# Where the attention probabilities are normalized in the last five steps of a decoder layer

## The chip, the cores and the metric

The kernel runs on one core of a Trainium2 chip. The metric is the time on the device of one execution, in microseconds (us); the time before is the median of three runs. Engines are named as the profile names them: PE is TensorE's matrix products and PEld its weight loads, DVE is VectorE, ACT is ScalarE, POOL is GpSimd, SP is the queue that issues most of the transfers.

## What is computed

One decoder layer on 64 sequences of 64 tokens with 128 features, float32. A state-space mixer comes first, then a cross attention, then a mixture of 32 experts with four chosen per token; each is followed by a layer norm. What matters here is the attention:

```
x, lat = layer_norm(ctx), layer_norm(latents)
q = lat @ Wq;  k, v = split(concat([x, lat]) @ Wkv)       # 16 heads of 64
dots = einsum('bhid,bhjd->bhij', q, k) * scale
attn = softmax(dots, axis=-1)
out = einsum('bhij,bhjd->bhid', attn, v) @ Wout
x = layernorm(latents + out)
logits = x @ router_w.T + router_bias                     # top 4 of 32 experts
```

The softmax is made as max, exp(x - max) with its row sums, reciprocal of the sums, product of the exponentials with the reciprocal. The last of these is the row normalization that the change is about.

## The kernel before

**Phases.** `setup_phase` (to L195) prepares weights. `mixer_phase` (L198 to L567) makes the state-space part. `back_phase` (L598 to L1840) makes the attention, the routing, the experts, the shared expert and the last norm. Each engine has its own program, in which its instructions stand in order; they meet at semaphores only.

**The attention** handles four sequences per step, 16 steps (k = 0 to 15, `AS`), after a lead-in step k = -1. A step has eight slots (s = 0 to 7) and starts eight units. A unit is one sequence and half of the heads: a 128 x 512 block of probabilities, in four pieces of 128 columns. The work is software-pipelined by hand. In slot s every engine does, for different units:

- PE (`step`, L1005): scores of unit s+2 into psS (L1024), values of unit s into psO (L1032), one query piece of the next step (L878, `query`), the transpose of unit s+1's normalized probabilities (L1058), two heads' share of the output projection (L996, `project`). In slot 0 also the transposes of the next step's kv rows (L1066); in slots 2, 4 and 5 small products for the router and the step's result (L967, L975, L1002).
- DVE (`step`, L1593): negated row maximum of unit s+2 (nmx, L1611); low part of the attention output of unit s-1 (oT_lo, L1617); copy of the transposed probabilities of unit s+1 (pT, L1639); reciprocal of the row sums of unit s+2 (rec, L1654). Besides: low part of the latents in slot 1 (L1599), statistics for the norm of the context in slots 1 and 2 (L1622, L1625), low part and logits of the router in slots 3 and 4 (L1451, L1458, L1460), in slot 5 the residual sum, the top 4 and, behind the reciprocal, their one-hot form (hot, L1478) and mask (L1482), in slot 6 statistics for the step's norm (L1579, L1583), and at the end of slot 7 that norm, two operations of 128 x 128 (x2s, L1591).
- ACT (`step`, L1223): four exponentials of unit s+2 with their row sums (probs, L1236), copy of the query piece (L882), high part of the output of unit s (L1250); in slots 4 and 5 the normalization of the context rows of two steps on (kvn, L841).
- POOL (`step`, L1385): first what `around` (L1410) gives it, then the product of unit s+2's exponentials with the reciprocals (pnorm, L1393). `around` has the norm's scales in slot 3 (L825 to L832), the multiplication of the context rows by the gain in slot 6 (kvn, L1416; it waits for ACT's rows), in slot 7 the root for x2s (`spread`, L1406 and L1408, waits for L1583) and the addition of the shift (kvtok, L1422; it waits for the value products of the step). Gain, shift and scales are there up to step 13.

**Sending rows.** From step 11 on POOL also sends rows of the first half of the tokens to their experts: `some` (L1376) issues indirect transfers (L573, `scatter`), 2, 2, 2, 1, 2, 2, 1 and 0 in the eight slots, behind that slot's product. 64 are to be sent; the rest is sent after step 15 (L1426), then 64 for the second half (L1427 to L1430), as soon as DVE has written their places (L1544). The expert steps follow when these have landed.

**Waits around the product.** On POOL it waits for the reciprocal (`s_rc`) and for the transpose of the unit that last used its buffer (`s_T`). PE's transpose waits for it (`s_pn`), ACT's exponentials and DVE's reciprocal of the next unit but one do as well. Both buffers of the pair (`pr`, `pn`) are float32 of 128 x 4 x 128 in SBUF.

`steady` (L733) runs steps -1, 0 and 1, then three rounds of a loop of two steps, then steps 8 to 15 written out; only in written-out steps is `k` a number of the program.

Of the kernel before, what the change touches and what calls it, by code (L numbers as in the profile page):

```python
# [13 lines left out]
ALU = mybir.AluOpType  # L14
AX = mybir.AxisListType

P = 128
# [27 lines left out]
def at_least(eng, sem, n):  # L45

    if not (isinstance(n, int) and n <= 0):
        eng.wait_ge(sem, n)
# [549 lines left out]
def back_phase(nc, ctx, t, w, ctx_in, xall, xs_rows, y_rows, out, bank, sems, rest, base):  # L598
# [10 lines left out]
    NSH = TILES // G4  # L609
    LATE = range(SH0, GT // G4)  # L610
    LAST = AS * UNITS
    ctx_rows = ctx_in.rearrange("(k i j) q d -> j k q i d", k=AS, j=2)
    xs_g = [r.rearrange("(g i p) d -> g p i d", i=G4, p=P) for r in xs_rows]
    y_g = [r.rearrange("(g i p) d -> g p i d", i=G4, p=P) for r in y_rows]
# [21 lines left out]
    pr, pn = ([a.at(f"{n}{j}", [P, 4, P], two + 4096 * i + 2048 * j) for j in range(2)] for i, n in enumerate(("probs", "pnorm")))  # L636
# [21 lines left out]
    rec = [a.sb(f"rec{j}", [P, 4]) for j in range(2)]  # L658
# [91 lines left out]
    def routed(k):  # L750

        return not isinstance(k, int) or k >= 2
# [146 lines left out]
    def sync(sp):  # L899
        def weights(half):  # L900
            e = slice(E // 2 * half, E // 2 * (half + 1))
            sp.dma_start(w3[:, e, 0:P], w["gate_w"][:, e, :]).then_inc(s_wt, 16)
            sp.dma_start(w3[:, e, P:2 * P], w["up_w"][:, e, :]).then_inc(s_wt, 16)
            sp.dma_start(w3[:, e, 2 * P:3 * P], w["down_w"][:, e, :]).then_inc(s_wt, 16)
# [6 lines left out]
        weights(0)  # L911
        sp.wait_ge(s_O, LAST)
        weights(1)

        sp.wait_ge(s_Np, LAST)
        sp.wait_ge(s_sc[0], 16 * TOPK * GT)
# [43 lines left out]
    def tensor(pe):  # L960
        def route_x(k, front):
            if front is not None:
                pe.wait_ge(s_ll, k + 2 if front else AS)
                pe.wait_ge(s_kvT, k + 2 if front else AS)
            pe.wait_ge(s_x2s, 2 * (k - 1))
            for i in range(2):
                last = pe.transpose(psX[:, i * P:i * P + P], x2s[:, i, :], t["ident"][:, :])  # L967
            last.then_inc(s_rt, 1)
# [21 lines left out]
        def project(hd):  # L990

            for j in range(2):
                nh, nl = t["n_hi"][:, hd + j, :], t["n_lo"][:, hd + j, :]
                o_hi, o_lo = (o[:, hd + j, :, :].rearrange("p b q -> p (b q)") for o in (oh, ol))
                for m, (l, r) in enumerate(((nh, o_hi), (nh, o_lo), (nl, o_hi))):
                    last = pe.matmul(psN[:, 0:AT], l, r, start=(hd + j == 0 and m == 0), stop=(hd + j == HEADS - 1 and m == 2))  # L996
            last.then_inc(s_Np, 1)

        def finish(bank):

            for i in range(2):
                last = pe.transpose(bank[:, i * P:i * P + P], res[:, i * P:i * P + P], t["ident"][:, :])  # L1002
            last.then_inc(s_fp, 1)
# [84 lines left out]
        def turn(q):  # L1088
            pe.wait_ge(s_x2c, 2 * q + 2)
            at_least(pe, s_xl, q)  # L1090
            if q == 0:
                pe.wait_ge(s_q, LAST)
            if q == SH0:
# [69 lines left out]
        route_x(AS, False)  # L1163
        pe.wait_ge(s_ol, LAST)
        project(8)
# [5 lines left out]
        pe.wait_ge(s_res, AS)  # L1171
        pe.wait_ge(s_ptc, LAST)
        finish(psT)
# [35 lines left out]
    def scalar(act):  # L1209
# [112 lines left out]
        route_h(AS)  # L1322
        act.wait_ge(s_Np, LAST)
        act.activation(res[:, :], psN[:, 0:AT], ACT.Copy).then_inc(s_res, 1)
# [25 lines left out]
    def gpsimd(pl):  # L1350
# [34 lines left out]
        def step(k, par, first=0):  # L1385
            prep, front, core, tail = active(k)
            for s in range(first, UNITS):
                around(k, par, s)
                n, p2, u, there = unit(k, par, s + 2)
                if there:  # L1390
                    pl.wait_ge(s_rc, n + 1)
                    at_least(pl, s_T, n - 1)
                    pl.tensor_tensor(pn[u % 2][:, :, :], pr[u % 2][:, :, :],  # L1393
                                     rec[u % 2][:, :].rearrange("p (c o) -> p c o", o=1).broadcast_to([P, 4, P]), ALU.mult).then_inc(s_pn, 1)
                if isinstance(k, int) and 11 <= k < AS:
                    some((2, 2, 2, 1, 2, 2, 1, 0)[s])
                if isinstance(k, int) and k == 10 and s >= 4:
                    meet(s - 4)
                if isinstance(k, int) and (k, s) in ((-1, 6), (0, 1)):
                    rest["row_scales"](pl, MS + k + 1)  # L1400
                if isinstance(k, int) and (k, s) == (0, 4):
                    constants()
# [43 lines left out]
    def vector(dve):  # L1446
# [146 lines left out]
        def step(k, par, first=0):  # L1593
            prep, front, core, tail = active(k)
            for s in range(first, UNITS):
# [9 lines left out]
                n, p2, u, there = unit(k, par, s + 2)  # L1605
# [7 lines left out]
                n, p2, u, there = unit(k, par, s - 1)  # L1613
# [21 lines left out]
                n, p2, u, there = unit(k, par, s + 1)  # L1635
# [14 lines left out]
                n, p2, u, there = unit(k, par, s + 2)  # L1650
                if there:
                    dve.wait_ge(s_P, n * 4 + 4)
                    at_least(dve, s_pn, n - 1)
                    dve.reciprocal(rec[u % 2][:, :], sm[u % 2][:, :]).then_inc(s_rc, 1)  # L1654
                if s == 5 and routed(k):
                    route_hot(k)
                if s == 7 and tail:
# [293 lines left out]
```

## Time and profile before

| | us |
|---|---|
| median of three runs | 1028.63 (1028.4 to 1028.79) |
| the profiled execution | 1029.24 |
| its span on the core | 1027.4 |
| DVE busy in the span | 717.0 (70%) |
| PE busy | 895.9 (87%) |
| ACT busy | 620.9 (60%) |
| POOL busy | 493.1 (48%) |

The span is the time from the first to the last instruction of the profiled execution; around it lie 1.8 us. "Busy" counts instructions at work, not waits at semaphores. PE is shown busy by a model of when pipelined products end, so its share is no measure of full use. In a timeline each line gives start, duration, engine, line of the kernel, operation, output and inputs; the bracket at the end gives the idle time ahead of the instruction and what ended it. Consecutive instructions of an engine overlap by up to 0.1 us in such rows. Several instructions of one kind can be merged in a row ("x2"), with their joint duration.

### The profile page before, as it was taken

How to read it: one execution, taken by the hardware profiler on the slowest of the kernel's cores; microseconds unless marked ns; L12 is line 12 of the kernel's file. 1: busy time of each engine (PE TensorE's matmuls, PEld its weight loads, DVE VectorE, ACT ScalarE, POOL GpSimd, SP SyncE). 2: the span in 40 equal slices, each digit the busy share in tenths (PEclk: the TensorE clock that was granted, in tenths of full speed). 3: DMA queues.
4: the chain of work that ended last, by engine and by line, in shares of the span. 5: the costliest groups of instructions: out<-in, count | busy, mean ns of one | idle time of the engine just before them, and what ended most of it. 6: DMA issues, size and time to landing. Idle time of an engine off the chain costs nothing.

```text
span 1027.4 us, 19677 instructions
## 1 busy us (share of the span) xinstructions
PE 895.9 (87%) x5992; PEld 753.6 (73%) x5992; DVE 717.0 (70%) x1757; ACT 620.9 (60%) x1799; POOL 493.1 (48%) x573
## 2 busy tenths in 40 slices
PE   3729999789999999999999899999879979999970
PEld 3416666578888788887887778777669969987860
DVE  3328899946667777677777877767787536785568
ACT  3628888658777677776777667766435535543310
POOL 1000100536433444334443778776557757777772
PEclk9779999989999999999999999999999989999995
DMA  6790010000000000000000032000447757872222
GB/s 201 249 353 22 10 31 1 12 11 11 11 1 12 10 10 10 0 10 11 12 11 2 24 106 78 24 24 27 131 120 216 222 174 191 218 185 52 52 76 76
DMA packets 86918, 77.07 MB, mean 75 GB/s; under 512 B 8768, under 2 KB 76736, under 8 KB 85952
## 3 DMA queue, kind: packets, MB, share of 16 engines
q1 hardware_dynamic: 78656, 59.43, 19.3%
q0 software_dynamic: 8192, 16.79, 5.8%
q8 instruction: 34, 0.56, 0.2%
q14 instruction: 36, 0.29, 0.1%
HBM read 38.44 MB, written 35.65 MB: 72 GB/s over the span
## 4 chain that ended last, share of the span: by engine, by line
PE 46%; POOL 14%; DVE 12%; issue 11%; ACT 9%; SPq 4%; DMA 1%; DVEq 0%; ACTq 0%; POOLq 0%
POOL xs_rows L573 9%; PE PZ L1032 6%; PE PB L878 6%; PE PA L1024 6%; PE PU L996 5%; PE PB L1058 4%; SPq L268 3%; POOL pnorm L1393 3%; PE PB L1117 2%; PE PA L1137 2%; PE PZ L1137 2%; PE PZ L1109 2%; PE PU L1147 2%; PE PA L1109 2%; ACT probs L1236 2%
## 5 line engine op out<-in xcount | busy, mean ns | idle before, releaser
L1236 ACT ACTIVATE probs<-PA,nmx 128x128 f32<-128x128 f32 x512 | 181.6, 368 | 152.6 <-DVE nmx L1611 152.2
L1393 POOL TENSOR_TENSOR pnorm<-probs,rec 128x512 f32<-128x512 f32 x128 | 134.2, 1048 | 229.9 <-DVE rec L1654 229.5
L579 POOL DMA_INDIRECT got<-y_rows,rows x128 | 125.0, 977 | 45.5 <-issue 37.5
L573 POOL DMA_INDIRECT xs_rows<-xall,rows x128 | 126.5, 989 | 42.2 <-issue 33.7
L1032 PE MATMUL PZ<-pT,kvtok 128*128 128x512 f32 x256 | 133.0, 601 | 13.1 <-DVE pT L1639 13.0
L878 PE MATMUL PB<-lat_hi,m_parts 128*128 128x256 f32 x492 | 139.5, 346 | 4.6 <-DVE lat_lo L1599 4.3
L1024 PE MATMUL PA<-kvT,qT 128*128 128x128 f32 x1024 | 134.8, 275 | 0.0
L1639 DVE COPY pT<-PB 128x512 f32<-128x512 f32 x128 | 88.2, 689 | 58.5 <-PE PB L1058 57.6
L1024 PEld LDWEIGHTS PA<-kvT,qT 128*128 128x128 f32 x1024 | 125.3, 191 | 0.5 <-issue 0.5
L996 PE MATMUL PU<-oT_hi,n_parts 128*128 128x256 f32 x512 | 122.4, 302 | 1.1 <-DVE oT_lo L1617 1.0
L1611 DVE TENSOR_REDUCE nmx<-PA 128x4 f32<-128x512 f32 x128 | 87.6, 684 | 50.3 <-PE PA L1024 50.1
L878 PEld LDWEIGHTS PB<-lat_hi,m_parts 128*128 128x128 f32 x492 | 84.2, 188 | 31.8 <-issue 19.6
L1236 ACT ACTIVATION_READ_ACCUMULATOR probs<-PA,nmx 128x1 f32 x512 | 104.8, 205 | 0.0
L996 PEld LDWEIGHTS PU<-oT_hi,n_parts 128*128 128x128 f32 x512 | 87.6, 189 | 2.7 <-DVE oT_lo L1617 2.2
L1617 DVE TENSOR_TENSOR oT_lo<-PZ,oT_hi 128x512 fp32r<-128x512 f32 x127 | 86.5, 681 | 0.7 <-ACT oT_hi L1250 0.2
L1058 PE MATMUL PB<-ident,pnorm 128*128 128x128 f32 x512 | 77.7, 274 | 5.8 <-POOL pnorm L1393 5.7
L1250 ACT ACTIVATE oT_hi<-PZ 128x512 fp32r<-128x512 f32 x128 | 79.2, 619 | 4.9 <-PE PZ L1032 4.9
L1137 PE MATMUL PA<-x,w_now 128*128 128x128 f32 x384 | 75.7, 279 | 0.3 <-DVE w_now L1717 0.3
L1137 PE MATMUL PZ<-x,w_now 128*128 128x128 f32 x384 | 75.3, 278 | 0.0
L882 ACT ACTIVATE qT<-PB 128x512 f32<-128x512 f32 x123 | 75.1, 611 | 0.0
L996 PE MATMUL PU<-oT_lo,n_parts 128*128 128x256 f32 x256 | 71.9, 281 | 0.0
L878 PE MATMUL PB<-lat_lo,m_parts 128*128 128x256 f32 x246 | 69.0, 280 | 0.0
(250 smaller groups left out, 2006.5 us busy)
## 6 DMA issues: line engine op xcount, KB each, us to landing
xs_rows<-zero_rows SPq DMA_DIRECT2D x24, 512.0 KB, 5.6
xj<-xs_rows SPq DMA_DIRECT2D x48, 256.0 KB
y_rows<-yj SPq DMA_DIRECT2D x48, 256.0 KB, 2.4
xin<-in_x_dram SPq DMA_DIRECT2D x8, 256.0 KB, 4.2
raw<-in_ctx_dram SPq DMA_DIRECT2D x32, 64.0 KB, 2.3
raw<-xall SPq DMA_DIRECT2D x32, 64.0 KB, 2.1
xs_rows<-xall,rows POOLq DMA_INDIRECT x128
w<-in_L_ffn_gate_w_dram SPq DMA_DIRECT2D x2, 1024.0 KB, 6.4
```

Source lines behind the costliest of these rows:

```text
L573: pl.indirect_dma_start(xs_rows[g][:, :], bass.IndirectOffsetOnAxis(ap=rows[:, k, i:i + 1], axis=0), xall[:, i, :], None).then_inc(s_sc[g] ...
L579: pl.indirect_dma_start(got[:, i % GT * TOPK + k, :], None, y_rows[:, :], bass.IndirectOffsetOnAxis(ap=rows[:, k, i:i + 1], axis=0)).then_ ...
L878: last = pe.matmul(dst[:, j * AT:j * AT + AT], l, r, start=(m == 0), stop=(m == 2))
L996: last = pe.matmul(psN[:, 0:AT], l, r, start=(hd + j == 0 and m == 0), stop=(hd + j == HEADS - 1 and m == 2))
L1024: last = pe.matmul(psS[u % 2][:, c * P:c * P + P], qT[g][:, b, 2 * c:2 * c + 2, :].rearrange("p h q -> p (h q)"), kvT[p2][:, b * P:b * P + ...
L1032: pe.matmul(psO[u % 2][:, :], kvtok[p2][:, u % AB, :], pt[u % 2][:, :], start=True, stop=True).then_inc(s_O, 1)
L1058: last = pe.transpose(psT[:, c * P:c * P + P], pn[u % 2][:, c, :], t["ident"][:, :])
L1137: last = pe.matmul(dst[j % 2][:, i * P:i * P + P], ws[j * G4 + i][:, lo:lo + P], x4[j % 2][:, i * P:i * P + P], start=True, stop=True)
L1236: act.activation(pr[u % 2][:, c, :], psS[u % 2][:, c * P:c * P + P], ACT.Exp, bias=nmx[u % 2][:, c:c + 1], accum_out=sm[u % 2][:, c:c + 1] ...
L1393: pl.tensor_tensor(pn[u % 2][:, :, :], pr[u % 2][:, :, :], rec[u % 2][:, :].rearrange("p (c o) -> p c o", o=1).broadcast_to([P, 4, P]), AL ...
L1611: dve.tensor_reduce(nmx[u % 2][:, :], psS[u % 2][:, :].rearrange("p (c m) -> p c m", m=P), AX.X, ALU.max, negate=True).then_inc(s_mx, 1)
L1639: dve.tensor_copy(pt[u % 2][:, :], psT[:, :]).then_inc(s_ptc, 1)
```

## The change

In the written-out steps from 11 on (`BUSY = 11`), the product of the exponentials with the reciprocals is issued by VectorE, directly behind the reciprocal of the same unit, and no longer by GpSimd. Operands, buffers and semaphores are the same. All else is unchanged, the sending of rows on GpSimd included.

```diff
     LAST = AS * UNITS
+    BUSY = 11
...
             for s in range(first, UNITS):
                 around(k, par, s)
                 n, p2, u, there = unit(k, par, s + 2)
-                if there:
+                if there and not (isinstance(k, int) and k >= BUSY):
                     pl.wait_ge(s_rc, n + 1)
                     at_least(pl, s_T, n - 1)
                     pl.tensor_tensor(pn[u % 2][:, :, :], pr[u % 2][:, :, :],
...
                     dve.wait_ge(s_P, n * 4 + 4)
                     at_least(dve, s_pn, n - 1)
                     dve.reciprocal(rec[u % 2][:, :], sm[u % 2][:, :]).then_inc(s_rc, 1)
+                if there and isinstance(k, int) and k >= BUSY:
+                    dve.wait_ge(s_rc, n + 1)
+                    at_least(dve, s_T, n - 1)
+                    dve.tensor_tensor(pn[u % 2][:, :, :], pr[u % 2][:, :, :],
+                                      rec[u % 2][:, :].rearrange("p (c o) -> p c o", o=1).broadcast_to([P, 4, P]), ALU.mult).then_inc(s_pn, 1)
                 if s == 5 and routed(k):
                     route_hot(k)
```

## Rows read from the trace of the kernel before

**Rows 1.** The page: the chain that ended last, share of the span by engine.
```profile
PE 46%; POOL 14%; DVE 12%; issue 11%; ACT 9%; SPq 4%; DMA 1%; DVEq 0%; ACTq 0%; POOLq 0%
```

**Rows 2.** Busy time in steps 8, 11 to 14, 15: stretch, length, engines (instructions), clock, DMA.
```profile
475.58:507.28 31.70, 30.75 (x222) 26.29 (x220) 23.45 (x62) 23.00 (x89) 13.35 (x16) 1.00 0.04 10
576.19:610.13 33.94, 31.46 (x220) 26.35 (x220) 25.98 (x70) 23.00 (x89) 26.54 (x29) 1.00 0.13 36
610.13:643.52 33.39, 31.46 (x220) 26.35 (x220) 24.20 (x62) 23.01 (x89) 25.24 (x28) 1.00 0.38 116
643.52:676.91 33.39, 31.44 (x220) 26.34 (x220) 24.18 (x62) 23.00 (x89) 25.22 (x28) 1.00 0.07 25
676.91:708.90 31.99, 30.55 (x216) 25.86 (x217) 22.32 (x54) 21.49 (x85) 21.13 (x22) 1.00 0.08 26
708.90:735.72 26.82, 22.82 (x146) 17.18 (x144) 19.94 (x49) 14.96 (x62) 19.09 (x20) 1.00 0.13 36
```

**Rows 3.** Timeline of VectorE in step 12: slot 1, slots 5 to 7, next slot 0.
```profile
614.19 0.42 DVE L1599 TENSOR_TENSOR lat_lo<-PU,lat_hi 128x256 fp32r<-128x256 f32 x1 [1.63 <-ACT kvT L1255]
...
629.48 0.69 DVE L1611 TENSOR_REDUCE nmx<-PA 128x4 f32<-128x512 f32 x1 [0.31 <-PE PA L1024]
...
633.04 0.16 DVE L1654 RECIPROCAL rec<-psum_row 128x4 f32<-128x4 f32 x1
...
633.36 1.24 DVE L1478 TENSOR_TENSOR hot<-iota_e,topf 128x256 bf16<-128x256 f32 x1
634.63 0.59 DVE L1482 TENSOR_REDUCE mask<-hot 128x64 bf16<-128x256 bf16 x1
635.14 0.68 DVE L1611 TENSOR_REDUCE nmx<-PA 128x4 f32<-128x512 f32 x1
...
637.67 0.66 DVE L1611 TENSOR_REDUCE nmx<-PA 128x4 f32<-128x512 f32 x1
...
641.29 2.31 DVE L1591 TENSOR_SCALAR x2s<-a_h,f_mv,f_rstd 128x128 f32<-128x128 f32 x2 [0.61 <-POOL f_rstd L1408]
643.52 0.68 DVE L1611 TENSOR_REDUCE nmx<-PA 128x4 f32<-128x512 f32 x1
...
645.78 0.18 DVE L1654 RECIPROCAL rec<-psum_row 128x4 f32<-128x4 f32 x1 [0.38 <-ACT probs L1236]
```

**Rows 4.** Timeline of GpSimd, step 12, slots 5 to 7.
```profile
633.28 1.04 POOL L1393 TENSOR_TENSOR pnorm<-probs,rec 128x512 f32<-128x512 f32 x1 [0.56 <-DVE rec L1654]
...
636.77 1.29 POOL L1416 TENSOR_TENSOR kvn<-kvn,gain 128x512 f32<-128x512 f32 x1
...
641.25 1.27 POOL L1422 TENSOR_TENSOR kvtok<-kvn,shift 128x512 f32<-128x512 f32 x1
642.48 1.03 POOL L1393 TENSOR_TENSOR pnorm<-probs,rec 128x512 f32<-128x512 f32 x1
```

**Rows 5.** Timeline of ScalarE, step 12, slot 5.
```profile
632.54 0.90 ACT L841 ACTIVATE kvn<-raw,a_nb,a_rstd 128x128 f32<-128x128 f32 x2
```

**Rows 6.** Timeline of VectorE behind the attention, where GpSimd computes nothing.
```profile
739.42 0.42 DVE L1478 TENSOR_TENSOR hot<-iota_e,topf 128x256 bf16<-128x256 f32 x1
...
743.56 0.60 DVE L1591 TENSOR_SCALAR x2s<-a_h,f_mv,f_rstd 128x128 f32<-128x128 f32 x2
```

**Rows 7.** One line's instructions, three lines: ns min/median/max, first and last start.
```profile
L505 DVE TENSOR_TENSOR delta_lo<-delta,delta_hi x16: 680/690/694, 44.7 to 194.5; 128x512 fp32r<-128x512 f32 x16
...
L1534 DVE TENSOR_TENSOR hit<-hot,place x4: 673/683/692, 754.9 to 774.6; 128x512 f32<-128x512 bf16 x4
...
L573 POOL DMA_INDIRECT xs_rows<-xall,rows x128: 956/962/1282, 580.3 to 837.7; - x128
```

**Rows 8.** Timeline of step 8, slots 5 and 6: VectorE's compare, GpSimd's gain.
```profile
498.57 1.24 DVE L1478 TENSOR_TENSOR hot<-iota_e,topf 128x256 bf16<-128x256 f32 x1
...
499.49 1.47 POOL L1416 TENSOR_TENSOR kvn<-kvn,gain 128x512 f32<-128x512 f32 x1
```

**Rows 9.** Timeline of VectorE behind the last slot of step 15.
```profile
734.51 0.60 DVE L1591 TENSOR_SCALAR x2s<-a_h,f_mv,f_rstd 128x128 f32<-128x128 f32 x2 [1.40 <-POOL f_rstd L1408]
```

## The prediction

> **What bounds the kernel now.** I read the chain of waits of the whole page first, then the busy times of single attention steps, then the timelines of one step. The change lies wholly in steps 11 to 15 of the attention. It begins with the first slot of step 11, at 576.19 us, and ends with slot 5 of step 15. I name slots by `s` in the code. Three things are to be seen.
>
> First, the chain of the whole kernel runs through TensorE for 46% and GpSimd for 14%, VectorE only for 12% [rows 1]. In step 8, in which GpSimd sends no rows, TensorE is busy 30.75 of 31.70 us; step 12, with the sending, takes 33.39 us with TensorE busy 31.46 and VectorE 24.20 [rows 2] (so does step 13). So sending costs 1.69 us a step, and TensorE leaves at most 1.93 us to gain in one.
>
> Second, these 1.7 us are lost in slots 5 to 7. VectorE does no waiting from the row maximum at 635.14 until after the one at 637.67, and then spends 2.31 us on two small normalizations (x2s) that take 0.60 us for both where GpSimd computes nothing [rows 3, 6]. They lie under GpSimd's shift (641.25, 1.27 us) and its row normalization (642.48, 1.03 us) [rows 4]. The one-hot compare is the same story: 1.24 us at 633.36 beside a row normalization that began at 633.28 and ended at 634.32, and 0.42 us where GpSimd is idle [rows 3, 4, 6].
>
> Third, the blocking works both ways: in step 8 the multiplication by the gain takes 1.47 us on GpSimd [rows 8], 1.29 in step 12 [rows 4]; it started 0.32 us before the end of such a one-hot compare.
>
> **What the change adds.** 38 products move: units 2 to 7 of steps 11 to 15 and units 0 and 1 of steps 12 to 15, 5 x 6 + 4 x 2. On VectorE, a product of the same size with both inputs in SBUF takes 0.69 us [rows 7]. Independent instructions start about 0.09 us before the end of the one ahead (x2s to the next row maximum), dependent ones about 0.04 us after it (compare to mask) [rows 3]. So behind the reciprocal (0.17 us) the product starts 0.21 us after the reciprocal did, and what follows starts 0.60 us later still: 0.81 us in place of 0.09, which is **0.72 us more per unit**, 5.8 us per step of eight. The broadcast of the row's factor I price at nothing, since the one-hot compare broadcasts both inputs and takes 0.42 us for 256 columns, 0.69 being what 512 take elsewhere [rows 6, 7].
>
> **What it gives back.** Where no other GpSimd arithmetic takes their place, the compare returns 0.82 us and x2s 1.71. VectorE's net is +3.3 us a step, on 33.39 - 24.20 = 9.2 us idle [rows 2, 3]. In slots 0 to 4 the addition lies under the waits for TensorE and for the copy of kv (1.63 us in slot 1 [rows 3]); I cost it at nothing there. If that cover were gone it would cost up to 5 x 0.72 = 3.6 us a step.
>
> GpSimd loses 8 x 1.04 = 8.3 of 25.24 us and no longer stands in line with the units: its scatters (0.96 us each [rows 7]) run ahead until the next wait on another engine. So the multiplication by the gain no longer starts at 636.77, behind a product and two scatters, but as soon as ScalarE has written its input, at 632.54 + 0.90 = 633.44 [rows 5]. That is just when VectorE does its new product and the compare.
>
> **Slots 5 to 7 of step 12, with that collision.** Reciprocal at 633.04 [rows 3]; product 633.28 to 633.97; the waiting gain takes over for 1.28 us, to 635.25; the compare ends 0.28 us behind it, as it does now behind the product (634.60 against 634.32), so at 635.53, 0.93 us later than now. The next row maximum moves from 635.14 to 636.07. The exponentials of a unit are complete 2.26 us after its row maximum began (643.52 to 645.78, where VectorE waited for them [rows 3]). VectorE now stands in front of them with the product queued behind: 636.07 + 2.26 + 0.81 = 639.14 for the row maximum of slot 7 (now 637.67), and 639.14 + 2.26 + 0.81 = 642.21 for x2s. I take x2s as free of GpSimd: the shift waits for nothing but the value product of slot 7, which stands in the first half of that slot on TensorE, x2s at its end. It takes 0.60 less 0.09, so slot 0 of the next step starts at 642.7 instead of 643.52: **0.8 us gained**.
>
> The Trainium skill, page "SBUF — State Buffer", section "SBUF: two separate sides", says that the pair of SBUF ports shared by VectorE and GpSimd is an exclusive lock, held for the whole instruction, by a VectorE operation with two SBUF inputs among others. The compare's 1.24 against 0.42 us agrees. Without that rule the collision would be nothing and the step would gain what the second case below has; by it the sum is the one that I take.
>
> **Without the collision.** Product to 633.97, compare to 634.5, next row maximum at 635.05; VectorE's own work then lasts until a reciprocal at 637.55, next row maximum 638.36; 638.36 + 2.26 + 0.81 + 0.51 = 641.94, which is 1.6 us gained, almost all of the 1.69 us that step 8 shows as the floor.
>
> **Steps 14 and 15** have no gain and shift. Step 14 (31.99 us, TensorE 30.55 [rows 2]): I take 0.5 us, between nothing and the 1.4 us that TensorE leaves. In step 15 no queries are made, so TensorE works 22.82 of 26.82 us, and GpSimd's queue of one product and two scatters (1.04 + 2 x 1.27, nearly 3.5 us) paces the slots; VectorE's new chain paces them at 2.26 + 0.81 = 3.07 us, TensorE with the router work near 3.3. I take 0.5 us for slots 0 to 4. At the end x2s waited 1.40 us for a GpSimd root that stood behind scatters [rows 9]; without them x2s and the last low parts come about 1.3 us sooner. Together 1.8 us, bounds 0.8 and 2.6.
>
> **Sum.** 3 x 0.77 + 0.5 + 1.8 = 4.6 us. Behind the attention the chain is the second half's routing on VectorE, then 64 scatters on GpSimd, which starts them when their rows are written; the last four scatters of the first half merely vanish from an idle stretch. So the gain is handed on whole. The profiled execution took 1029.24 us for a span of 1027.4; the median of the runs is 1028.63, 0.6 us less. 1028.6 - 4.6 = **1024.0 us**.
>
> **Rivals.**
> (A, 0.50) As above: 1022.5 to 1025.5.
> (B, 0.24) The gain finds no collision (it takes its turn in a hole of VectorE), or its cost stays under TensorE's work. 3 x 1.6 + 0.9 + 2.1 = 7.8, so 1020.8 us. For it: step 8's 31.70 us. Against it: ScalarE's end at 633.44 is tied to the same row maximum (629.48) as the reciprocal at 633.04 [rows 3, 5], so they meet in every step that has a gain.
> (C, 0.17) VectorE is held more often: by the gain in slot 5, by the root for x2s in slot 6, by the four-column root behind slot 2. A second wait of 0.8 us per step takes away all that steps 11 to 13 win; the last two steps still bring some: about 1027.3 us, no change to measure. For it: VectorE has no wait of its own left in slots 5 to 7.
> (D, 0.07) Slower: the new product, with its two SBUF inputs, waits for scatters too. Its place is every slot, 38 times, and scatters now run back to back. Per step VectorE would need 24.2 + 3.3 + 8 x 0.96 x f, plus the 1.63 us for kv that nothing fills; that passes 33.4 us once f, the share of a scatter that a product waits, is over about 0.55. At f = 0.75 a step takes 34.9, and 4.75 steps make +7: 1036 us. Against it: the products with `hot` in the second half run under scatters and take 673 to 692 ns [rows 7], and x2s at 743.56 takes 0.60 us beside one [rows 6].
> The same page of the Trainium skill, in its box on the "DVE blocks DMA" trap, says that GpSimd cannot write descriptors while VectorE has both ports. By that the scatters would stretch rather than VectorE; scatters of 962 ns at the median and 1282 at the most [rows 7] leave room for it, and GpSimd has some 16 us spare per step (33.39 - 25.24 + 8.3), so it changes nothing in the sum.
> The last 0.02 is for anything else.
>
> **How the numbers follow.** Time of A: 1024.0. The range goes from B's 1020.8 with half a microsecond for its own bounds, 1020.3, to C's upper side, 1027.6; it leaves out D and the tails. About 0.2% of the time, 2.1 us, is what a measurement can tell from no change. Faster by more: nearly all of A and B and a little of C, 0.76. Within: most of C and the tail of A, 0.15. Slower: D and a little, 0.09.
>
> **What would show it.** In the profile after: 38 products on VectorE of about 0.69 us, 90 left on GpSimd; x2s at 0.6 for two in steps 11 to 15; in steps 11 to 13 the gain starting within 0.7 us of the end of a VectorE product, and the compare still 1.2 us or more; spacings of row maxima of about 3.1 us in slots 6 and 7; steps 12 and 13 of 32.6 us. Steps of 31.7 with a compare of 0.42 say B. Steps of 33.4 with more long products say C. Products of 1.2 us and more all along say D. A change in time behind the attention that is not the shift of its end would make the prediction wrong in a way that I have not priced.

## The result, and the profile after

The changed kernel takes **1025.94 us** (median of 8 runs, 1022.28 to 1027.68) beside 1029.1 us for the kernel before in 8 runs on the same chip (1028.4 to 1030.75): a ratio of 0.9962, with a 95% interval of 0.9948 to 0.9976. The profiled execution took 1027.68 us and is thus the longest of the eight.

The page of the kernel after, total span, busy times and the chain that ended last:

```profile
span 1025.9 us, 19675 instructions
...
PE 895.2 (87%) x5990; PEld 756.3 (74%) x5992; DVE 735.7 (72%) x1795; ACT 620.5 (60%) x1799; POOL 456.3 (44%) x535
...
PE 50%; DVE 14%; ACT 9%; issue 9%; POOL 9%; SPq 4%; DMA 1%; DVEq 0%; ACTq 0%; POOLq 0%
```

GpSimd's share of the chain falls from 14% to 9%, TensorE's rises from 46% to 50% [rows 1]. VectorE is busy 18.7 us longer than before and GpSimd 36.8 us less (717.0 and 493.1 in the table of before).

The instructions of one line, for the two lines that now share the product and for the scatters (ns min/median/max, first and last start):

```profile
L1659 DVE TENSOR_TENSOR pnorm<-probs,rec x38: 691/692/741, 581.1 to 726.2; 128x512 f32<-128x512 f32 x38
...
L1394 POOL TENSOR_TENSOR pnorm<-probs,rec x90: 1034/1041/1975, 219.5 to 577.2; 128x512 f32<-128x512 f32 x90
...
L573 POOL DMA_INDIRECT xs_rows<-xall,rows x128: 955/962/1473, 579.6 to 835.3; - x128
```

The broadcast of the row factor costs VectorE nothing: 692 ns is what the products of [rows 7] take. None of the 38 is longer than 741 ns, although scatters of 962 ns at the median start beside them all the time. The scatters' own median stays as it was, and the longest goes from 1282 to 1473 ns [rows 7].

Busy time by stretch (length, then PE, PEld, DVE, ACT, POOL, clock, DMA), steps 11 to 13 of the kernel after:

```profile
578.26:610.80 32.54, 30.26 (x215) 25.66 (x215) 29.59 (x78) 23.00 (x89) 20.62 (x24) 1.00 0.20 57
610.80:643.35 32.55, 30.77 (x222) 26.31 (x220) 28.05 (x71) 23.00 (x89) 17.33 (x21) 1.00 0.32 99
643.35:675.87 32.52, 30.76 (x222) 26.29 (x220) 28.03 (x70) 23.02 (x89) 17.34 (x21) 1.00 0.08 25
```

Against [rows 2], steps 12 and 13 are 0.84 and 0.87 us shorter, step 11 is 1.40 shorter. VectorE's busy time in step 12 went from 24.20 to 28.05 us, 3.85 more (forecast 3.3, with a compare that gives back its 0.82; it gave nothing), GpSimd's from 25.24 to 17.33.

The spacing of the row maxima (L1612) is the length of a slot. Worked out from their starts in both traces:

```
slot              0     1     2     3     4     5     6     7     step
step 12 before   4.40  3.36  3.68  3.61  4.30  5.66  2.53  5.85   33.39
step 12 after    4.41  3.38  3.66  3.61  4.39  6.18  3.30  3.62   32.55
step 11 before   4.40  3.36  3.70  3.58  4.84  5.68  2.52  5.86   33.94
step 11 after    4.41  3.40  4.02  3.71  3.90  6.18  3.30  3.62   32.54
step 14 before   4.40  3.19  3.84  3.61  4.06  5.67  2.53  4.69   31.99
step 14 after    4.40  3.21  3.84  3.61  4.39  5.20  3.29  3.58   31.52
```

In step 12 slot 7 gives back 2.23 us, and slots 5 and 6 take 0.52 and 0.77 of them. Why can be read in the timelines. VectorE after, from the row maximum of slot 5 of step 12 to that of the next step (start, duration, engine, line, operation, and in brackets the idle time ahead and its releaser):

```profile
630.25 0.68 DVE L1612 TENSOR_REDUCE nmx<-PA 128x4 f32<-128x512 f32 x1
...
632.14 0.69 DVE L1640 COPY pT<-PB 128x512 f32<-128x512 f32 x1 [0.28 <-PE PB L1059]
...
633.48 0.16 DVE L1655 RECIPROCAL rec<-psum_row 128x4 f32<-128x4 f32 x1
633.68 0.69 DVE L1659 TENSOR_TENSOR pnorm<-probs,rec 128x512 f32<-128x512 f32 x1
634.29 0.17 DVE L1473 CAST topf<-topi 128x8 f32<-128x8 uint32 x1
634.49 1.39 DVE L1479 TENSOR_TENSOR hot<-iota_e,topf 128x256 bf16<-128x256 f32 x1
...
636.43 0.68 DVE L1612 TENSOR_REDUCE nmx<-PA 128x4 f32<-128x512 f32 x1
...
638.90 0.14 DVE L1655 RECIPROCAL rec<-psum_row 128x4 f32<-128x4 f32 x1
639.08 0.73 DVE L1659 TENSOR_TENSOR pnorm<-probs,rec 128x512 f32<-128x512 f32 x1
639.73 0.68 DVE L1612 TENSOR_REDUCE nmx<-PA 128x4 f32<-128x512 f32 x1
...
641.20 0.69 DVE L1640 COPY pT<-PB 128x512 f32<-128x512 f32 x1 [0.19 <-PE PB L1059]
...
642.19 0.69 DVE L1659 TENSOR_TENSOR pnorm<-probs,rec 128x512 f32<-128x512 f32 x1
642.80 0.62 DVE L1592 TENSOR_SCALAR x2s<-a_h,f_mv,f_rstd 128x128 f32<-128x128 f32 x2
643.35 0.68 DVE L1612 TENSOR_REDUCE nmx<-PA 128x4 f32<-128x512 f32 x1
```

GpSimd after, the same stretch:

```profile
634.30 1.30 POOL L1417 TENSOR_TENSOR kvn<-kvn,gain 128x512 f32<-128x512 f32 x1 [5.84 <-ACT kvn L842]
...
639.34 1.05 POOL L1409 TENSOR_TENSOR f_rstd<-f_ve,mhalf 128x2 f32<-128x2 f32 x1
640.38 1.27 POOL L1423 TENSOR_TENSOR kvtok<-kvn,shift 128x512 f32<-128x512 f32 x1
```

ScalarE after, the normalization of the context rows in slot 5:

```profile
633.31 0.90 ACT L842 ACTIVATE kvn<-raw,a_nb,a_rstd 128x128 f32<-128x128 f32 x2
```

Three things are to be seen. The two small normalizations (x2s) take 0.62 us where they took 2.31 [rows 3]: the shift is over at 641.65, and no product follows it on GpSimd. GpSimd is idle for 5.84 us ahead of the gain, which begins 0.09 us after ScalarE has written its rows (634.21). VectorE's product ends in the same 0.1 us, and the compare behind it takes 1.39 us. And from the reciprocal to what follows in slots 6 and 7 there is 0.83 us (638.90 to 639.73), in which VectorE has no idle time: here the new product stands in its way. What it costs there, experiment 7 tries.

### The profile page after: what moved, and what is told of

Read it like the earlier page. It is cut to its first block, busy times and chain, and to the rows that moved or that the text cites. A ratio compares the mean times of both kernels' runs of the same rounds, so it can differ in the third digit from the quotient of the medians.

```text
span 1025.9 us, 19675 instructions
## 1 busy us (share of the span) xinstructions
PE 895.2 (87%) x5990; PEld 756.3 (74%) x5992; DVE 735.7 (72%) x1795; ACT 620.5 (60%) x1799; POOL 456.3 (44%) x535
## 4 chain that ended last, share of the span: by engine, by line
PE 50%; DVE 14%; ACT 9%; issue 9%; POOL 9%; SPq 4%; DMA 1%; DVEq 0%; ACTq 0%; POOLq 0%
PE PZ L1033 7%; PE PB L879 7%; PE PA L1025 7%; POOL xs_rows L573 6%; PE PU L997 5%; PE PB L1059 4%; SPq L268 3%; PE PB L1118 3%; PE PA L1138 2%; PE PZ L1138 2%; ACT probs L1237 2%; PE PZ L1110 2%; PE PU L1148 2%; PE PA L1110 2%; DVE nmx L1612 2%
## 5 line engine op out<-in xcount | busy, mean ns | idle before, releaser
L1394 POOL TENSOR_TENSOR pnorm<-probs,rec 128x512 f32<-128x512 f32 x90 | 94.7, 1052 | 203.5 <-DVE rec L1655 203.4
L1612 DVE TENSOR_REDUCE nmx<-PA 128x4 f32<-128x512 f32 x128 | 87.5, 683 | 38.7 <-PE PA L1025 37.8
L1744 DVE TENSOR_TENSOR hidT<-silu,PZ 128x512 f32<-128x512 f32 x48 | 33.0, 688 | 50.9 <-ACT silu L1301 50.5
## 6 DMA issues: line engine op xcount, KB each, us to landing
w<-in_L_ffn_gate_w_dram SPq DMA_DIRECT2D x2, 1024.0 KB, 6.9
```

What stands on the lines that cost most here:

```text
L1394: pl.tensor_tensor(pn[u % 2][:, :, :], pr[u % 2][:, :, :], rec[u % 2][:, :].rearrange("p (c o) -> p c o", o=1).broadcast_to([P, 4, P]), AL ...
L1612: dve.tensor_reduce(nmx[u % 2][:, :], psS[u % 2][:, :].rearrange("p (c m) -> p c m", m=P), AX.X, ALU.max, negate=True).then_inc(s_mx, 1)
```

## The experiments

All changes are shown against the kernel after the change, unless said otherwise.

**1. The gain a little later.** The collision is taken away with a wait for the compare's reduction, in front of the multiplication by the gain:

```
@@ around(), s == 6, behind the wait for kvn
+                if isinstance(k, int) and k >= BUSY:
+                    pl.wait_ge(s_mk, k - 1)
```

> The changed kernel, with one wait more: in steps 11 to 13 GpSimd's multiplication by the gain waits for the mask of slot 5 (VectorE), so that it cannot lie between the new product and the compare. Theory of the collision: the compare falls from 1.39 to 0.42 us, slot 5 from 6.18 to about 5.3 us, steps 12 and 13 from 32.55 to about 31.7 us, and the kernel is 2 to 2.5 us faster than the changed one (ratio to before 0.993 to 0.995). Rival, that the compare and slot 5 are long for another reason (the new product's own length, TensorE behind it): compare over 1 us, or slot 5 shorter but the step stays at 32.5 because TensorE bounds it.

1021.19 us (5 runs, 1019.53 to 1023.64), ratio 0.9929, interval 0.9916 to 0.9943. Step 12 by windows, VectorE's product and compare, GpSimd's gain, in that kernel:

```profile
607.59:639.11 31.52, 30.76 (x222) 26.30 (x220) 27.04 (x70) 22.96 (x89) 17.87 (x20) 1.00 0.39 122
```
```profile
630.46 0.69 DVE L1661 TENSOR_TENSOR pnorm<-probs,rec 128x512 f32<-128x512 f32 x1
...
631.26 0.42 DVE L1481 TENSOR_TENSOR hot<-iota_e,topf 128x256 bf16<-128x256 f32 x1
```
```profile
632.46 1.28 POOL L1419 TENSOR_TENSOR kvn<-kvn,gain 128x512 f32<-128x512 f32 x1 [7.23 <-DVE mask L1485]
```

The step issues its twelve scatters as before. The compare takes 0.42 us, slot 5 goes from 6.18 to 5.20, and the step from 32.55 to 31.52 us. Slots 0 to 4, 6 and 7 stay within 0.03 us. So the collision costs 1.03 us in each of the three steps that have a gain. That is 3.1 of the 3.8 us by which the attention is shorter than after the change (511.6 and 515.4 us); the other 0.67 lie at its end and are told of below.

**2. The product on VectorE from step 8.** Steps 8 and 9 send no rows.

```
-    BUSY = 11
+    BUSY = 8
```

> The changed kernel with the product on VectorE from step 8 on, so also in steps 8 to 10, in which GpSimd sends nothing. Theory: what the change wins comes only from x2s and the queue of scatters; in steps 8 and 9 slot 5 grows by 0.5, slot 6 by 0.8, slot 7 falls by 0.8, so they go from 31.70 to about 32.2 us, and step 10, full of extra VectorE work, loses more (1 to 2 us): 1.5 to 3 us slower than the changed kernel. Rival, that shortening GpSimd's queue helps wherever it is done: steps 8 and 9 at or under 31.7 us.

1028.36 us (10 runs, 1027.22 to 1029.91), ratio 0.9992, interval 0.9982 to 1.0001: no change against the kernel before can be told. Step 8 goes from 31.70 to 32.48 us: slot 5 from 5.68 to 6.16, slot 6 from 2.52 to 3.29, slot 4 from 4.06 to 4.40, slot 7 from 4.39 to 3.59. Step 10 goes from 36.70 to 39.09. So without the scatters the same slots move the same way, but slot 7 has only 0.8 us to give back, and the steps get longer. What makes the change pay in steps 11 to 14 is how late the sending had made GpSimd's work, which then lay in front of x2s.

**3. Slot 7's product alone.**

```
-                if there and not (isinstance(k, int) and k >= BUSY):
+                if there and not (isinstance(k, int) and k >= BUSY and s == 7):
...
-                if there and isinstance(k, int) and k >= BUSY:
+                if there and isinstance(k, int) and k >= BUSY and s == 7:
```

> The changed kernel with only slot 7's product on VectorE (steps 11 to 14), the other seven on GpSimd. Theory of the shared port pair: x2s loses only the second of its two waits, the shift still stands in its way since GpSimd is as late as before; x2s falls from 2.31 to about 1.7 us, slot 6 stays at 2.5, slot 7 falls from 5.85 to about 5.3, step 12 is about 32.8 us; step 15 stays at 26.8 us; 2 us faster than before. Rival, that slot 7's product alone makes the win: step 12 at 32.5 or less.

1027.06 us (10 runs), ratio 0.9977, interval 0.9968 to 0.9987. Step 12 is 32.67 us: slot 7 falls from 5.85 to 5.12, the others stay. x2s takes 1.55 us, so the shift in front of the product accounts for 0.95 of its 1.71 us excess over [rows 6], and the product for 0.76. One product moved out of eight gives most of what all eight give in a step (0.72 of 0.84).

**4. The kernel before with nothing sent in the attention.** All 64 scatters follow it instead.

```
-                    some((2, 2, 2, 1, 2, 2, 1, 0)[s])
+                    some(0)
```

> The kernel before, with no rows sent in steps 11 to 15: all 64 of the first half are sent behind the attention, so its total time is of no interest. Theory: the 1.7 us that a sending step takes more come from GpSimd's queue being full, so steps 12 and 13 take 31.7 us like step 8, slot 7 4.4 and slot 4 4.06 us, x2s 1.55. Rival, that they are the cost of later steps themselves (transfers of weights, clock): 33.4 us as before.

The whole takes 1090.59 us, since the scatters now come late. Step 12 of this kernel:

```profile
608.12:639.81 31.69, 30.75 (x222) 26.30 (x220) 23.44 (x62) 22.99 (x89) 13.36 (x16) 1.00 0.31 90
```

It is step 8's 31.70 [rows 2] again, with a compare of 1.24 us and x2s of 1.55. So the 1.7 us come with the sending. That they lie in GpSimd's queue, as the prediction had it, and not in the transfers is seen in experiment 1: its step 12 issues the same twelve scatters and takes 31.52 us.

**5. The product behind the compare in slot 5.** `route_hot` is called ahead of the new product and not behind it.

```
+                if s == 5 and routed(k):
+                    route_hot(k)
                 if there and isinstance(k, int) and k >= BUSY:
...
-                if s == 5 and routed(k):
-                    route_hot(k)
```

> The changed kernel with slot 5's product behind the one-hot compare and the mask instead of ahead of them. Theory that VectorE's two-input operations and GpSimd's gain exclude each other, whichever comes: the compare falls to 0.42 us, the gain starts behind it, and now the product of slot 5 is the one that waits, 1.2 us or more instead of 0.69 in steps 11 to 13 (0.69 in 14 and 15); slot 5 still 5.9 to 6.3 us, steps 12 and 13 about 32.5. Rival, that only the compare suffers from the gain: product 0.69 everywhere, slot 5 at 5.2, steps at 31.5.

One run of 1022.22 us. VectorE's compare and product, and GpSimd's gain, in step 12:

```profile
630.66 0.43 DVE L1479 TENSOR_TENSOR hot<-iota_e,topf 128x256 bf16<-128x256 f32 x1
...
631.63 1.34 DVE L1661 TENSOR_TENSOR pnorm<-probs,rec 128x512 f32<-128x512 f32 x1
```
```profile
631.15 1.28 POOL L1417 TENSOR_TENSOR kvn<-kvn,gain 128x512 f32<-128x512 f32 x1 [5.84 <-ACT kvn L842]
```

Now the compare is free and the product is held: 0.65 us more in place of the compare's 0.97. Slot 5 is 5.79 us and the step 32.13, shorter than expected (5.9 to 6.3, and about 32.5). Whichever of the two meets the gain pays, and it pays nearly what is left of the gain when its turn comes: 0.80 us here, 1.11 after the change.

**6. The product twice, from step 12.** The second copy goes to `hit`, which nothing reads until behind the attention.

```
+                    if k >= 12:
+                        dve.tensor_tensor(hit[u % 2][:, :, :]..., pr[u % 2][:, :, :],
+                                          rec[u % 2][:, :]..., ALU.mult)
```

> The changed kernel with the product made twice on VectorE from step 12 on (the first into an unused buffer), so its cost is doubled and what waits for it comes 0.6 us later. Theory: VectorE in the changed kernel has 4.5 us idle per step, mostly waits for TensorE in slots 2 to 4 and for the copy of kv in slot 0; slots 5, 6 and 7 grow by 0.6 us each, slot 1 by most of it, the others by little: steps 12 and 13 go from 32.5 to 34.5 to 35.5 us, slower than with the product on GpSimd (33.39). Rival, that TensorE bounds the step and VectorE has room: 33.0 or less.

One run of 1035.74 us. Step 12 takes 34.65 us: slots 1, 6 and 7 are 0.6 us longer than after the change, slot 5 is 0.33 longer, slots 0 and 2 to 4 differ by at most 0.08. This gives the price of a second product in each slot: nothing where VectorE waits for another engine, 0.6 us where it doesn't. It is not what taking the first one away would give back, as experiment 7 shows for slot 6. One product more is still hidden in slot 1, two are not. The gain again falls among VectorE's work; the instruction that waits for it here is the smallest of all, a conversion of eight columns (0.17 us in the kernel after):

```profile
632.41 1.45 POOL L1417 TENSOR_TENSOR kvn<-kvn,gain 128x512 f32<-128x512 f32 x1 [5.51 <-ACT kvn L842]
```
```profile
632.63 1.26 DVE L1473 CAST topf<-topi 128x8 f32<-128x8 uint32 x1
```

**7. With the later gain, slot 6's product back on GpSimd.** Slot 6 is 0.77 us longer since its product moved.

```
-                if there and isinstance(k, int) and k >= BUSY:
+                if there and isinstance(k, int) and k >= BUSY and s != 6:
```

> gain_later with slot 6's product back on GpSimd, since slot 6 has no wait on VectorE that could hide it. Theory: slot 6 goes from 3.3 back to 2.55, slot 7 stays at 3.6, so the sending steps go from 31.52 to 30.8 to 31.1 us; ratio to before about 0.991. Rival, that TensorE is now the bound of these slots: slot 7 grows by what slot 6 loses, step 31.5, ratio 0.993.

A miss: 1022.68 us (5 runs, 1021.47 to 1023.2), ratio 0.9938, interval 0.9924 to 0.9951, which overlaps experiment 1's; the steps tell the two apart. Slot 6 is back at 2.53 us, but slot 7 is 5.13 instead of 3.6, and the step 32.30 instead of 31.52. GpSimd and VectorE in slots 6 and 7 of step 12:

```profile
636.39 1.04 POOL L1394 TENSOR_TENSOR pnorm<-probs,rec 128x512 f32<-128x512 f32 x1 [1.18 <-DVE rec L1657]
...
639.62 1.48 POOL L1425 TENSOR_TENSOR kvtok<-kvn,shift 128x512 f32<-128x512 f32 x1
```
```profile
638.47 0.69 DVE L1642 COPY pT<-PB 128x512 f32<-128x512 f32 x1 [0.85 <-PE PB L1059]
...
639.28 0.69 DVE L1661 TENSOR_TENSOR pnorm<-probs,rec 128x512 f32<-128x512 f32 x1
639.88 1.55 DVE L1594 TENSOR_SCALAR x2s<-a_h,f_mv,f_rstd 128x128 f32<-128x128 f32 x2
```

VectorE reaches its copy of slot 7's transposes earlier and then waits 0.85 us for TensorE, where it waits 0.19 us in the kernel after and 0.20 in experiment 1. TensorE does not wait for the product that GpSimd now makes: it works without a gap, and its transposes start 1.68 us after slot 6's value product in both experiments (634.68 to 636.36 in experiment 1, 636.15 to 637.83 here). **Slot 6's 0.77 us had lain in front of a wait and cost next to nothing**. In exchange the root and the shift run later on GpSimd, behind the product, and x2s is under the shift again.

**8. The same, with slot 7's product on VectorE in steps 2 to 10 too.**

```
+    def on_dve(k, s):
+        return s != 6 if isinstance(k, int) and k >= BUSY else s == 7 and routed(k)
```

> gain_later_slot6 with slot 7's product on VectorE also in steps 2 to 10. Theory: x2s loses its wait for the product but comes behind the new one; the shift is over by then, so slot 7 falls from 4.39 to 4.1 to 4.2 us in these nine steps, 2 us more gained: ratio about 0.989. Rival, that x2s was waiting for the shift alone: slot 7 at 4.4 or above, same time as gain_later_slot6.

A miss: 1024.48 us (5 runs), ratio 0.9953, interval 0.994 to 0.9967. The attention takes 515.4 us, experiment 7's 513.8; 0.8 of these 1.6 us lie at its end, where TensorE's clock fell (see below). x2s falls to 0.59 us in the steps of the loop, but slot 7 only to 4.37. VectorE and GpSimd at the end of such a slot:

```profile
505.84 0.90 DVE L1665 TENSOR_TENSOR pnorm<-probs,rec 128x512 f32<-128x512 f32 x1
506.67 0.59 DVE L1598 TENSOR_SCALAR x2s<-a_h,f_mv,f_rstd 128x128 f32<-128x128 f32 x2
```
```profile
504.90 1.29 POOL L1429 TENSOR_TENSOR kvtok<-kvn,shift 128x512 f32<-128x512 f32 x1
```

The product stands ahead of x2s and takes its place under the shift. Step 10 goes from 36.7 to 37.55 us, which is the rest.

**9. With the later gain, all products of steps 2 to 15 but step 10's on VectorE.** Experiment 2 carried back to step 2, without its collision and without step 10; the gain waits for the mask in all these steps.

```
+    def on_dve(k):
+        return routed(k) and not (isinstance(k, int) and k == 10)
```

> gain_later, with the product on VectorE and the later gain in all of steps 2 to 15 but step 10 (in which VectorE has the ranks of the first half to work out). Theory: what decides is that x2s and the compare meet no GpSimd arithmetic, sending or not. So the loop's steps go from 32.10 to about 31.6 us, step 8 from 31.70 to 31.5; 2 to 3.5 us more than gain_later, ratio 0.990 to 0.991. Rival, that the product on VectorE pays only where GpSimd is full of scatters: steps 2 to 9 the same or longer, ratio 0.993 or above.

1020.34 us (6 runs, 1016.52 to 1021.84), ratio 0.9906, interval 0.9889 to 0.9924. A step of the loop takes 32.01 us, not the 31.6 expected (32.10 before): slot 5 is 0.43 us shorter, but slot 4 0.4 longer. The attention lasts 510.8 us, experiment 1's 511.6; that is all of the gain from eight more steps. The total's ratio fell into the expected 0.990 to 0.991 all the same, which was luck.

**10. Experiment 1 again, on the chip of 9, 11 and 12.**

> gain_later once more, beside all_but_10: steps 11 to 14 at 31.52 us and a ratio within 0.992 to 0.994. Rival: the 0.9929 of the first time held chance of the stretches outside the attention, and it comes out at 0.995.

1019.75 us (6 runs, 1016.68 to 1023.1), ratio 0.992, interval 0.9901 to 0.9938, and an attention of 511.5 us beside 511.6: the attention repeats to 0.1 us, while the runs spread over 6.

**11. Experiment 7, with the shift behind x2s.**

```
@@ around(), in front of the shift
+                if isinstance(k, int) and k >= BUSY:
+                    pl.wait_ge(s_x2s, 2 * k)
```

> gain_later_slot6 with GpSimd's shift waiting for x2s in steps 11 to 13. In gain_later_slot6 x2s took 1.55 us and began 0.26 us behind the start of the shift. Theory that the shift is the whole of it: x2s falls to 0.60, slot 7 from 5.13 to about 4.2 us, slots 6 and 7 together to 6.7 to 6.8, as in gain_later (6.88) or a little under; steps 12 and 13 at 31.3 to 31.5 us. Rival, that slot 6's product on GpSimd holds up the transpose and the exponentials: slot 7 stays over 4.6.

One run of 1018.52 us. x2s takes 0.60 us, slot 7 4.16, slots 6 and 7 together 6.69 (experiment 1: 6.88, experiment 7: 7.66), the step 31.34. This confirms what experiment 7 was read to say: the shift was what had made it lose. It was one run; the reading rests on the steps.

**12. The same in steps 2 to 15 but 10.**

```
-                if there and not on_dve(k):
+                if there and not (on_dve(k) and s != 6):
...
+                if on_dve(k):
+                    pl.wait_ge(s_x2s, 2 * k)
```

> all_but_10 with slot 6's product on GpSimd and with GpSimd's shift waiting for x2s, in all of steps 2 to 15 but step 10. Theory from slot6_shift_later, in which slots 6 and 7 together took 6.70 us instead of 6.88: 0.2 us less in each of some twelve steps than all_but_10, so the attention takes about 508.5 us instead of 510.8 and the ratio to before is 0.988 to 0.991. Rival, that TensorE bounds the loop's steps: the attention stays at 510 to 511 us.

1019.27 us (5 runs, 1017.99 to 1020.13), ratio 0.9901, interval 0.9886 to 0.9916, the shortest attention of all, 508.9 us (expected 508.5). It takes about 10 us less than the kernel before and about 6 less than the change (0.9901 beside 0.9962). Between experiments 1, 9 and 12 the intervals of the totals overlap; that 12 is ahead is read from the attention's length.

## Why the prediction was right, and where its sizes were off

The forecast of 1024.0 us rests on case A, and its mechanism is in the main what happened: the compare is caught under the gain, x2s is free. One link of it, the gain held by the product, did not occur, and several sizes were off and nearly cancel. The measured median is 1025.94. By its steps:

**The products.** 38 of them at 692 ns, as priced. That the addition lies hidden in slots 0 to 4 is so in slots 0 to 3 of step 12 (all within 0.02 us) and nearly so in slot 4 (+0.09). In step 14 slot 4 is 0.33 us longer, as in step 8 of experiment 2; in step 12 it had been 0.24 us longer than there before the change, and that fell away.

**The collision.** The gain starts at 634.30, and the compare, from 634.49 on, has to wait for it. The compare takes 1.39 us, and mask and row maximum follow. So far it is as forecast. The link ahead of it is not: the prediction had the gain ready at 633.44, held by the product, and taking over as this ended. What released it was ScalarE, whose rows were ready 3.96 us after the slot's row maximum, as before; the gain began 0.09 us later, and so it did in experiment 5, where no product stood there (ScalarE's end 631.06, gain 631.15). The two met by timing, since the product had come sooner: the reciprocal starts 3.23 us after the slot's row maximum (630.25 to 633.48) where it was 3.56 [rows 3], which the forecast had kept. These 0.33 us are a wait for TensorE in front of VectorE's copy of the transposes, 0.28 us in the kernel after and 0.61 before:

```profile
631.70 0.69 DVE L1639 COPY pT<-PB 128x512 f32<-128x512 f32 x1 [0.61 <-PE PB L1058]
```

TensorE has no gap in front of those transposes in either kernel. They start 1.59 us after the slot's row maximum before and 1.26 us after the change: the new product of slot 4 puts that row maximum later beside TensorE's work, and the wait behind it shrinks by as much. So slot 5 became 0.52 us longer and not 0.93. The slot without the collision came sooner by nearly as much (5.20 us in experiment 1, forecast 635.05 - 629.48 = 5.57), so that the collision alone costs it 0.98 us, forecast 636.07 - 635.05 = 1.02. Taking the gain away from there removed it, putting the compare ahead moved it to the product; so the cause is shown. The Trainium skill, page "SBUF — State Buffer", section "SBUF: two separate sides", calls the pair of ports that VectorE and GpSimd share an exclusive lock held for the whole instruction. By that rule the compare, held after the change, and the product, held in experiment 5, had to change places, and the traces agree with it (compare 1.39 and 0.43 us, product 0.69 and 1.34).

**Slots 6 and 7** were forecast at 3.07 and 3.58 us and took 3.30 and 3.62. Slot 6 was reckoned from the 2.26 us that the exponentials need. But VectorE has no wait there, and its own work puts the reciprocal 2.47 us behind the row maximum, before the change and after it (636.43 to 638.90); the prediction's second case has this longer time (635.05 to 637.55), its first one not. Slot 5 was forecast 0.41 us too long and slot 6 0.23 too short, slot 4 0.09: these errors nearly cancel, which is luck.

**x2s.** 0.60 us expected in place of 2.31, 0.62 measured. So steps 12 and 13, forecast at 32.6 us, took 32.55 and 32.52.

**Rivals.** B's step is the one of experiment 1, 31.52 us (forecast 33.39 - 1.6 = 31.8). The collision costs a step 1.03 us, where the difference of A and B had 0.8. D falls: no product waits for a scatter. A little of C did occur: the root for x2s took 1.05 us beside the product at 639.08 (0.72 in experiment 11), but on GpSimd's side: x2s does not wait for it.

**The mis-sized terms.** The lengths are again those between row maxima:

```
                             predicted   measured
step 11                        0.77        1.40
steps 12, 13                   0.77 each   0.84, 0.87
step 14                        0.5         0.47
step 15, slots 0 to 4          0.5         0.69
end, to the last low parts     1.3         0.47
sum                            4.6         4.74
```

Two of them are off by over half a microsecond, and they cancel; this too is luck. The other terms hold; GpSimd's queue in step 15, 1.04 + 2 x 1.27 us, is 3.58 us and not nearly 3.5, and its slots had been 3.52. *Step 11* was taken to be as step 12. It is not: its slot 4 was 4.84 us long before, because VectorE's copy of the transposes waited 1.94 us for TensorE, whose transposes take the product of GpSimd. GpSimd and VectorE there, in the kernel before:

```profile
589.97 0.96 POOL L573 DMA_INDIRECT xs_rows<-xall,rows  x1 [0.30 <-issue]
...
591.39 1.04 POOL L830 TENSOR_TENSOR a_rstd<-a_ve,mhalf 128x4 f32<-128x4 f32 x1
...
592.66 1.05 POOL L1393 TENSOR_TENSOR pnorm<-probs,rec 128x512 f32<-128x512 f32 x1
```
```profile
594.46 0.69 DVE L1639 COPY pT<-PB 128x512 f32<-128x512 f32 x1 [1.94 <-PE PB L1058]
```

The product stood behind two scatters and the root for kv's scale. (In step 12 of the kernel before, the copy at this place waited 1.41 us.) On VectorE the product stands behind neither; the copy then waits 0.68 us and the slot is 3.90 us long:

```profile
595.76 0.69 DVE L1640 COPY pT<-PB 128x512 f32<-128x512 f32 x1 [0.68 <-PE PB L1059]
```

*The end*, from the last row maximum to the low parts of the last unit's output (oT_lo), was priced from x2s's wait of 1.40 us [rows 9] alone, which did fall to 0.54:

```profile
729.14 0.69 DVE L1640 COPY pT<-PB 128x512 f32<-128x512 f32 x1
...
731.10 0.60 DVE L1592 TENSOR_SCALAR x2s<-a_h,f_mv,f_rstd 128x128 f32<-128x128 f32 x2 [0.54 <-POOL f_rstd L1409]
...
732.35 0.69 DVE L1748 TENSOR_TENSOR oT_lo<-PZ,oT_hi 128x512 fp32r<-128x512 f32 x1 [0.65 <-ACT oT_hi L1251]
```

What took the gain is seen on TensorE. Its windows at the end of the attention, and its value product, after the change:

```profile
724.00:728.00 4.00, 3.51 (x24) 2.47 (x22) 3.86 (x15) 2.52 (x10) 0.00 (x0) 1.00 0.00 0
728.00:729.88 1.88, 0.36 (x4) 0.16 (x2) 1.84 (x7) 0.00 (x0) 0.00 (x0) 1.00 0.00 0
729.88:733.50 3.62, 3.62 (x12) 2.55 (x13) 1.97 (x6) 0.97 (x3) 0.92 (x2) 0.54 0.19 34
```
```profile
729.88 1.80 PE L1033 MATMUL PZ<-pT,kvtok 128*128 128x512 f32 x2 [1.52 <-DVE pT L1640]
```

and the same product in experiment 1:

```profile
724.63 1.12 PE L1033 MATMUL PZ<-pT,kvtok 128*128 128x512 f32 x2 [1.52 <-DVE pT L1642]
```

TensorE waited 1.52 us, and for the next 3.6 us its granted clock was 0.54, near the lower of its two levels (1.2 GHz), where it had been 1.00 (2.4 GHz). In experiment 1, with the same code from there on and the same wait, it stayed at the upper level (1.00 over the 3.6 us from its product's start); the product took 1.12 us instead of 1.80, and from the last row maximum to the last low parts it took 8.47 us instead of 9.14. Before the change it was 9.61 us, so with the clock at its upper level the end would have brought 1.14 us.

**Handed on whole.** From the last low parts to the last scatter there are 102.7 us before and 102.9 after, so that step holds. What does not is that nothing else moves. The span before divides into 214.8 us ahead of the attention, 520.2 in it and 292.4 behind; after the change into 217.0, 515.4 and 293.5. The attention gained 4.8 us, the sum 4.6. The 3.3 us on the two other parts, which the change does not touch, come and go between executions: in the fourteen profiled executions the first part is 212.8 to 217.0 us long, and the last, leaving experiment 4 out, 290.6 to 293.9. This is of the size of the 5.4 us over which the changed kernel's runs spread, and of the 1.9 us between 1024.0 and the median. Only one execution of each kernel was profiled, so that it is the cause of them is not shown. What causes the variation stays open; the granted clock does not tell the lengths of the first part apart (0.90 with 214.8 us before, 0.91 with 217.0 us after). The medians moved by 3.2 us, less than the 4.6 forecast. In experiment 10 the attention is 8.7 us shorter than before and the median 9.6: there too the total follows the attention to within one or two microseconds.

**Slot 6.** The prediction counted slot 6's longer chain as a cost and added it up with the others. Experiment 7 shows that a step is not a sum of such slots: taken away there, most of the 0.77 us reappeared as a wait for TensorE in slot 7 (0.85 us in place of 0.20). The total came out right since slot 7 was reckoned from VectorE's own work, and this was also nearly TensorE's.

## What to carry to other kernels

Where VectorE and GpSimd hold each other up, count what a moved instruction frees for the others, not only its own time: here eight products cost VectorE 3.85 us of busy time in a step and the step is still 0.84 us shorter, because two small operations were no longer held up for 1.7 us. Then look at what comes early on the engine that was relieved and where it lands; one wait in front of it took 1.03 us off such a step, more than the 0.84 of the change itself (0.9929 against 0.9962 in all). Find out, slot by slot, in which slots the engine waits anyway. Doubling a piece of work tells what more of it would cost there, and only removing it tells what it costs now: slot 6 paid 0.6 us for a second product and gave back next to nothing for the first. And compare steps, not totals, when other parts of the kernel vary by two microseconds.

## What was unexpected in the hardware

- An instruction of VectorE that is as small as a conversion of 128x8 waits under a GpSimd multiplication as long as a large one: 1.26 us instead of 0.17 (experiment 6).
- The other way round, a GpSimd root of 128x2 takes 1.05 us instead of 0.72 beside a VectorE product (the kernel after, and experiment 11), and the shift 1.48 instead of 1.28 (experiment 7, and experiment 1).
- After the same wait of 1.5 us TensorE's value product took 1.12 or 1.13 us in seven of ten profiled executions and 1.80, 1.96 and 1.88 us in the other three (after the change, experiments 6 and 8). It took 1.12 or 1.13 us in all four in which the wait was 1.27 us or less. What decides among the ten stays open.
